# Second attention: narrow query tiles' heads handled together, tiles taken alternately narrow and wide

## What was changed

Heads of a narrow tile are laid side by side in one `pS` tile of 1024 columns and make one visit: four heads for query tiles 0 and 1, two for tiles 2 and 3, one for the others. A visit has one mask over all its heads, and one wait of each kind; the minima and exponentials are still made head by head. Transposes of several heads share a PSUM bank and one copy where they fit (four heads of tile 0, two of tile 1). The query tiles of a pass come in the order 0, 7, 1, 6, 5, 2, 4, 3 or its reverse. The steps of the inserted work are renumbered, the chunks of the division become tiles 0, 1, 6, 7 and 2, 3, 4, 5, `nmax` gets 16 columns, the output copy of a grouped visit comes ahead of the mask, `pO` is cleared two stages earlier, and one step of splitting values (`part(1, 1)`) moves among the last gelus. The first attention keeps its items: there a visit is one item.

```diff
-FACTORS_AT = 21
+FACTORS_AT = 6
+INVERTED_AT = 3
+NMAX = 16
...
-NORM_STEPS = {1: ("ym", 2), 2: ("ym", 3), 9: ("xm", 2), 11: ("xm", 3)}
+NORM_STEPS = {0: ("ym", 2), 1: ("ym", 3), 3: ("xm", 2), 4: ("xm", 3)}
 SECOND_BATCH = collections.defaultdict(list)
 for _j in (2, 3):
-    SECOND_BATCH[15 + _j].append(("N", _j))
+    SECOND_BATCH[9 + _j].append(("N", _j))
     for _what in range(5):
-        SECOND_BATCH[20 + 2 * ((_j - 2) * 5 + _what)].append(("Q", (_j, _what)))
+        SECOND_BATCH[14 + 2 * ((_j - 2) * 5 + _what)].append(("Q", (_j, _what)))
 for _k in range(FC1 + 2):
-    SECOND_BATCH[82 + 2 * _k].append(("W", _k))
+    SECOND_BATCH[52 + 2 * _k].append(("W", _k))
+
+
+def heads_at_once(heads, qt):
+
+    return 1 if heads == HPC else max(1, TPB * 2 // slot_tiles(qt))
+
+
+def slot_tiles(qt):
+    return 1 << qt.bit_length()
+
+
+def slot_width(qt):
+    return slot_tiles(qt) * P
+
+
+ALTERNATING = [0, 7, 1, 6, 5, 2, 4, 3]
+CHUNKS = ([0, 1, 6, 7], [2, 3, 4, 5])
...
-        tiles = list(range(ST)) if heads > 2 else [t + h * (ST // 2) for t in range(ST // 2) for h in range(2)]
+        tiles = ALTERNATING if heads > 2 else [t + h * (ST // 2) for t in range(ST // 2) for h in range(2)]
...
-        self.n = len(self.items)
+        self.visits, self.place = [], []
+        for i, (_, _, qt, h) in enumerate(self.items):
+            slot = h % heads_at_once(heads, qt)
+            if slot == 0:
+                self.visits.append([])
+            self.place.append((len(self.visits) - 1, slot * slot_width(qt)))
+            self.visits[-1].append(i)
+        self.first = [v[0] for v in self.visits] + [len(self.items)]
+        self.n = len(self.visits)
...
-                c, b, qt, h = self.items[step - 2]
-                for k0 in range(0, qt + 1, TPB):
-                    self.add(step, "T", (step - 2, k0, min(TPB, qt + 1 - k0)), [copies[len(self.rounds) % len(copies)]])
+                qt = self.items[self.first[step - 2]][2]
+                together = max(1, TPB // (qt + 1))
+                visit = self.visits[step - 2]
+                for n in range(0, len(visit), together):
+                    for k0 in range(0, qt + 1, TPB):
+                        self.add(step, "T", (visit[n:n + together], k0, min(TPB, qt + 1 - k0)), [copies[len(self.rounds) % len(copies)]])
...
-                    if step == CHUNK * heads * q + FACTORS_AT:
+                    if step == self.chunk_end(q) + FACTORS_AT:
...
+    def chunk_end(self, q):
+        return self.place[CHUNK * self.heads * (q + 1) - 1][0]
+
+    def group(self, v):
+        return self.visits[v][-1] // self.heads
+
+    def ends_group(self, v):
+        return 0 <= v < self.n and self.items[self.visits[v][-1]][3] == self.heads - 1
+
+    def columns(self, tile, v):
+        qt, n = self.items[self.first[v]][2], len(self.visits[v])
+        return tile[:, 0:n * slot_width(qt)].rearrange("p (h k) -> p h k", h=n)[:, :, 0:(qt + 1) * P]
...
+                values = pairs[:, 0:4:3, :] if which == 0 else pairs[:, 1:3, :]
...
-                        nc.scalar.copy(PT[:, g % 2, h, k0 * P:(k0 + nk) * P], pT[r % TBANKS][:, 0:nk * P])\
-                            .then_inc(a["cp_act"], 1)
-
-                def exponential(i):
-                    if i < plan.n:
+                        nc.scalar.copy(PT[:, g % 2, h:h + n, k0 * P:(k0 + nk) * P],
+                                       pT[r % TBANKS][:, 0:n * nk * P].rearrange("p (h k) -> p h k", h=n)).then_inc(a["cp_act"], 1)
...
+                    if k == 1 and v >= NPROB:
+                        act.wait_ge(a["t"], plan.round_of[v - NPROB] + 1)
+                    for i in plan.visits[v]:
                         _, b, qt, h = plan.items[i]
-                        n, g = (qt + 1) * P, plan.group(i)
-                        if k == 1 and i >= NPROB:
-                            act.wait_ge(a["t"], plan.round_of[i - NPROB] + 1)
+                        n, g = (qt + 1) * P, i // plan.heads
...
-                        src = probs[:, i % NPROB, :] if k == 0 else Sm[:, i % NMASK, :]
-                        nc.scalar.activation(probs[:, i % NPROB, 0:n], src[:, 0:n], ACT.Exp,
-                                             bias=nmax[:, i % 4:i % 4 + 1], scale=-1.0,
+                        off = plan.place[i][1]
+                        src = probs[:, v % NPROB, :] if k == 0 else Sm[:, v % NMASK, :]
+                        nc.scalar.activation(probs[:, v % NPROB, off:off + n], src[:, off:off + n], ACT.Exp,
+                                             bias=nmax[:, i % NMAX:i % NMAX + 1], scale=-1.0,
...
                     gelu(m, 2)
                     gelu(m, 3)
                     part(1, 0)
+                    continue
+                if m == E + AHEAD + 4:
+                    gelu(m, 0)
+                    gelu(m, 1)
                     part(1, 1)
+                    gelu(m, 2)
+                    gelu(m, 3)
+                    weights_turned(1)
...
-                def mask(i):
-
-                    n = (plan.items[i][2] + 1) * P
-                    dve.wait_ge(a["s"], i + 1)
-                    if i >= NMASK:
-                        dve.wait_ge(a["p"], i - NMASK + 1)
-                    nc.vector.tensor_scalar(Zb[i % NMASK][:, 0:n], pS[i % 2][:, 0:n], 0.0, MASKED,
+                def mask(v):
+
+                    dve.wait_ge(a["s"], v + 1)
+                    if v >= NMASK:
+                        dve.wait_ge(a["p"], plan.first[v - NMASK + 1])
+                    nc.vector.tensor_scalar(plan.columns(Zb[v % NMASK], v), plan.columns(pS[v % 2], v), 0.0, MASKED,
                                             ALU.is_equal, ALU.mult).then_inc(a["z"], 1)
 
-                def maximum(i):
-                    qt = plan.items[i][2]
+                def maximum(v):
+                    if k == 1:
+                        dve.wait_ge(a["z"], v + 1)
+                    for i in plan.visits[v]:
+                        item_maximum(v, i)
...
+                        nc.vector.tensor_tensor_reduce(Sm[:, v % NMASK, off:off + n], pS[v % 2][:, off:off + n],
+                                                       Zb[v % NMASK][:, off:off + n], -(DH1 ** -0.5), 3e38, ALU.add, ALU.min,
+                                                       nmax[:, i % NMAX:i % NMAX + 1]).then_inc(a["mx"], 1)
...
+                    at_once = finished and k == 1 and len(plan.visits[i - QUEUED - 1]) > 1
+                    if at_once:
+                        outputs(plan.group(i - QUEUED - 1))
                     if i < plan.n and k == 1:
                         mask(i)
-                    if finished:
+                    if finished and not at_once:
...
+            dve.wait_ge(proj1_copied, 10)
+            nc.vector.memset(pO[:, 0:P], 0.0).then_inc(pO_cleared, 1)
             sums(E + 6, (0, 1))
             sums(E + 7, (0, 1))
-            nc.vector.memset(pO[:, 0:P], 0.0).then_inc(pO_cleared, 1)
...
-                def scores(i):
+                def scores(v):
+                    if v >= 2:
+
+                        pe.wait_ge(a["mx"], plan.first[v - 1])
+                    for i in plan.visits[v]:
+                        m = item_scores(v, i)
+                    m.then_inc(a["s"], 1)
...
-                            pe.wait_ge(a["p"], min(i - 1, plan.n))
+                            pe.wait_ge(a["p"], plan.first[min(i - 1, plan.n)])
...
+                                items, k0, nk = args
+                                for n, item in enumerate(items):
+                                    v, off = plan.place[item]
+                                    for kt in range(nk):
+                                        at_probs = off + (k0 + kt) * P
+                                        m = nc.tensor.transpose(pT[r % TBANKS][:, (n * nk + kt) * P:(n * nk + kt + 1) * P],
+                                                                probs[:, v % NPROB, at_probs:at_probs + P], ident)
```

More of the change, by code:

```diff
@@ L161, in chunk @@
         c, b, _ = self.order[CHUNK * q]
-        first = min(qt for _, _, qt in self.order[CHUNK * q:CHUNK * (q + 1)])
-        return c, b, first
+        tiles = sorted(qt for _, _, qt in self.order[CHUNK * q:CHUNK * (q + 1)])
+        return c, b, CHUNKS.index(tiles)
     def side_copied(self, what, args):
         return self.rounds[self.side(what, args)][2]["act"]
[L168 to L172, removed]
+    def chunk_end(self, q):
[7 more added lines that the diff above has]
+        return tile[:, 0:n * slot_width(qt)].rearrange("p (h k) -> p h k", h=n)[:, :, 0:(qt + 1) * P]
     def split_number(self, c, b, what, j):
@@ L288, in build @@
         rden = sb("rden", [P, 2, CHUNK, HPG])
-        nmax = sb("nmax", [P, 4])
+        nmax = sb("nmax", [P, NMAX])
         scratch = sb("scratch", [1, 3])
@@ L643, in normalise @@
                 plan = L[1]
-                c, b, first = plan.chunk(q)
-                values = attn1T[:, b, c, first * P:(first + CHUNK) * P]
+                c, b, which = plan.chunk(q)
```

(81 more changed lines are left out.)

## The computation

```python
def layernorm(x): return (x - x.mean(-1)) / sqrt(x.var(-1) + 1e-5)

x = x + layernorm(attn0(layernorm(x)))      # x: [2, 1024, 128] f32; 16 heads of 64, causal
x = x + layernorm(moe(layernorm(x)))        # 8 experts, top 2, at most 640 tokens each, gelu
x = x + layernorm(attn1(layernorm(x)))      # 16 heads of 8, causal
x = x + layernorm(ffn(layernorm(x)))        # ternary 128 -> 512 -> 128, plus a rank-16 path

def attn1(x):                               # the one that changes
    q, k, v = split(x @ qkv.T); q, k = rope(q), rope(k)
    scores = q @ k.T / sqrt(8)
    scores = scores * tril(ones)
    scores = where(scores == 0.0, -inf, scores)   # zeros inside the triangle are masked too
    return (softmax(scores) @ v) @ wo.T
```

## Where the time went without the edit

| | |
|---|---|
| median of 3 runs | 1179.07 us (1179.01 to 1183.75) |
| profiled execution | 1181.69 us, span 1179.9 us |
| TensorE (PE) | busy 1084.9 us, 92% |
| VectorE (DVE) | busy 838.7 us, 71% |
| ScalarE (ACT) | busy 807.9 us, 68% |
| GpSimd (POOL) | busy 414.4 us, 35% |

### Its profile

The page is one execution under the profiler, slowest core; times in us unless marked ns, Lnnn a source line. Parts: engine busy times, 40 slices in busy tenths (PEclk is TensorE's granted clock), DMA queues, the critical chain, the costliest instruction groups (busy, mean ns, idle before and its releaser), DMA issues.

```text
span 1179.9 us, 27795 instructions
## 1 busy us (share of the span) xinstructions
PE 1084.9 (92%) x10120; PEld 829.7 (70%) x10120; DVE 838.7 (71%) x2333; ACT 807.9 (68%) x1868; POOL 414.4 (35%) x405
## 2 busy tenths in 40 slices
PE   5999999999999999999999997998888888888876
PEld 3787888788887878888776664666566566556645
DVE  6665656565656656564643658999999999999964
ACT  3667666666666676662344444999999989999933
POOL 1995563545455655602300216054100100100043
PEclk8999999999999999999999997999999999999978
DMA  5222222323323222223100041021210211200001
GB/s 151 62 53 74 62 55 62 81 71 73 79 73 80 72 56 62 55 65 99 39 1 1 1 124 30 1 60 56 50 42 6 47 28 20 46 2 6 2 6 36
DMA packets 29176, 58.67 MB, mean 50 GB/s; under 512 B 4298, under 2 KB 12514, under 8 KB 29042
## 3 DMA queue, kind: packets, MB, share of 16 engines
q1 hardware_dynamic: 29042, 56.90, 19.6%
HBM read 25.29 MB, written 5.37 MB: 26 GB/s over the span
## 4 chain that ended last, share of the span: by engine, by line
PE 64%; DVE 11%; issue 10%; ACT 8%; POOL 5%; DMA 1%; SPq 1%; ACTq 0%; POOLq 0%; DVEq 0%
PE pT L1379 15%; PE pO L1287 15%; PE pS L1325 11%; DVE Zb L1053 5%; PE pS L1443 4%; ACT probs L824 4%; PE pT L1465 4%; PE pT L1238 4%; ACT PT L803 3%; PE pS L1414 2%; DVE Sm L1068 2%; PE pT L1242 2%; PE pS L1574 1%; POOL Kl L609 1%; DVE stats L932 1%
## 5 line engine op out<-in xcount | busy, mean ns | idle before, releaser
L1379 PE MATMUL pT<-cst,probs 128*128 128x128 f32 x2304 | 362.1, 284 | 48.1 <-ACT probs L824 39.7
L1379 PEld LDWEIGHTS pT<-cst,probs 128*128 128x128 f32 x2304 | 255.6, 142 | 135.6 <-ACT probs L824 92.9
L824 ACT ACTIVATE probs<-probs,nmax 128x128 f32<-128x128 f32 (+7 forms) x256 | 198.9, 777 | 130.3 <-DVE nmax L1063 129.4
L803 ACT COPY PT<-pT 128x512 f32<-128x512 f32 (+3 forms) x576 | 263.3, 480 | 20.9 <-PE pT L1379 19.0
L1063 DVE CUSTOM_DVE_ANT_0 probs<-pS,causal_wide 128x128 f32<-128x128 f32 (+7 forms) x256 | 192.2, 751 | 91.0 <-PE pS L1325 83.4
L1287 PE MATMUL pO<-PT,V 128*64 128x128 f32 (+1 forms) x4608 | 230.6, 277 | 3.7 <-DVE attnT L1033 1.1
L824 ACT ACTIVATE probs<-Sm,nmax 128x128 f32<-128x128 f32 (+7 forms) x256 | 200.1, 781 | 42.5 <-DVE nmax L1068 35.2
L1287 PEld LDWEIGHTS pO<-PT,V 128*64 128x64 f32 (+1 forms) x4608 | 180.4, 113 | 40.9 <-issue 33.0
L1053 DVE TENSOR_SCALAR Zb<-pS 128x128 bf16<-128x128 f32 (+7 forms) x256 | 192.2, 751 | 12.2 <-PE pS L1331 11.3
L1068 DVE CUSTOM_DVE_ANT_0 Sm<-pS,Zb 128x128 f32<-128x128 f32 (+7 forms) x256 | 193.4, 756 | 6.7
L1096 DVE COPY PT<-pT 128x256 f32<-128x256 f32 (+3 forms) x192 | 100.0, 521 | 115.8 <-PE pT L1379 114.5
(11 more groups left out here) (190 smaller groups left out, 1362.4 us busy)
## 6 DMA issues: line engine op xcount, KB each, us to landing
wq_t<-factors SPq DMA_DIRECT2D x32, 256.0 KB, 4.0
Qs<-Ql SPq DMA_DIRECT2D x30, 256.0 KB, 3.8
Kh<-Kh SPq DMA_DIRECT2D x30, 256.0 KB, 3.6
Kl<-Kl SPq DMA_DIRECT2D x30, 256.0 KB, 4.6
QS<-split_q SPq DMA_DIRECT2D x24, 192.0 KB
KS<-split_k SPq DMA_DIRECT2D x24, 192.0 KB
split_k<-parts SPq DMA_DIRECT2D x10, 256.0 KB, 2.9
w0s<-in_w SPq DMA_DIRECT2D x8, 192.0 KB, 4.0
```

What stands on the lines that cost most here:

```text
L803: nc.scalar.copy(PT[:, g % 2, h, k0 * P:(k0 + nk) * P], pT[r % TBANKS][:, 0:nk * P])\
L824: nc.scalar.activation(probs[:, i % NPROB, 0:n], src[:, 0:n], ACT.Exp, bias=nmax[:, i % 4:i % 4 + 1], scale=-1.0, accum_out=total).then_in ...
L1379: m = nc.tensor.transpose(pT[r % TBANKS][:, kt * P:(kt + 1) * P], probs[:, item % NPROB, (k0 + kt) * P:(k0 + kt + 1) * P], ident)
```

## On the chip

Run time went up by 0.93%.

| | median | runs | ratio to before (95% interval) |
|---|---|---|---|
| before, timed beside it | 1183.16 us | 10 | |
| after | 1193.26 us (1186.80 to 1200.61) | 10 | 1.0093 (1.0074 to 1.0111) |

The kernel became slower by 0.9%, where 16 us less were forecast, and its interval leaves no room for a gain. The two profiled spans are 1179.9 and 1191.3 us. Up to 715 us the two traces stand level: the first minimum of the second attention is at 715.6 us before and 714.5 us after. The last copy of an attention output is at 1121.3 us before and 1133.1 us after. From there to the end it is 58.6 and 58.2 us. The whole loss lies inside the second attention.

What follows compares the result with a forecast made beforehand. VectorE was taken to set the pace of the second attention, ScalarE close behind. From 1179 us, 13 for saved masks and copies and 3 for alternation came off: 1163 us, 8 times in 10 between 1154 and 1173.

Steps and rivals of the forecast that it cites:

- What the masks and copies save: Second attention: 10 of 32 masks per pass go, VectorE sheds 12.6 us; fewer copies, ScalarE 6.4; 13 us off in all.
- Alternation should give a little more: Second attention: mixing each pass's wide part, VectorE full, with its narrow part, where it waits more, gains 3 us.
- The moved work: Earlier clearing of the output bank and one split moved among the gelus: worth about nothing.
- The strongest way to the other side: Second attention: narrow visits load ScalarE, wide tiles' value products between; buffers failing, passes lose 2.5 us: 1183 us; slower 0.04.

Runs made afterwards that it cites:

- the first four experiments: Kernel after with second chunk's sums spread earlier: 1185.65 us; output copies ahead of every mask: 1177.93; both: 1174.71; tiles in order of width, sums early: 1168.68.

## Looking back

### Why the prediction was wrong

The forecast was 1163 us, 16 us less than before; the kernel took 1193.26 us beside 1183.16 for the kernel before.

**What the masks and copies save: right.** The forecast took 157 ns off VectorE for each mask saved and 160 ns off ScalarE for each copy saved, 12.6 and 6.4 us of busy time, and 13 us off the kernel. With heads grouped, query tiles left in order of width and one stall removed (GpSimd prepares the sums of the second chunk earlier, see below), VectorE's busy time fell by 11.7 us and ScalarE's by 8.1, and the kernel took 1168.68 us, 13.0 us below the kernel before by the medians and 10.9 by the ratio (0.9908, 0.9877 to 0.9938).

**"Alternation should give a little more", 3 us: wrong, and the main cause of the outcome.** With heads grouped and GpSimd's sums early in both, the kernel took 1185.65 us with wide and narrow tiles in turn and 1168.68 in order of width: alternating cost 17.0 us (15.5 by the ratios) where 3 us of gain were forecast. Most of it lies at one place. A narrow tile whose four heads are one visit stands right behind a wide one of four visits, so its value products come one step behind the wide tile's instead of four. They need the single output tile `pO` copied out, and VectorE did a mask of up to 1.22 us ahead of that 0.28 us copy. TensorE's weight loads waited 21.9 us for it in 350 us, up to 2.5 us at a time, and its matmuls 17.6 us of the same time; its scores came late and VectorE waited 27.2 us for them instead of 7.2. With nothing changed but the copy put ahead of the mask for the ungrouped tiles too, the kernel took 1177.93 us, 15.3 us less, and VectorE's waits for scores fell to 11.9 us; with the sums early as well it was worth 10.9 us (1185.65 to 1174.71). In order of width the same edit made 1168.90 us of 1168.68; by the ratios it gained 3.2 us (0.9881 against 0.9908), with intervals that overlap. So it is the order that makes the hand-over expensive. At full clock the wait itself lengthens two passes by 2.1 us (96.25 against 94.14), an estimated 8.4 us in eight; in the traces the rest stands with spells of the lower clock, as in the last two passes of the kernel with the whole change, which took 101.49 us at 0.95 of full speed.

**Why alternation had nothing to give.** The forecast reasoned with averages: VectorE full in the wide half of a pass, less so in the narrow half, hence mixing would level them. With alternation and no grouping the kernel took 1228.03 us, 45 us more than the kernel before, and two passes took 112.6 us, where the kernel before took 98.7 and 98.0. As the trace reads, what the engines share at any moment is a lead of two or three visits, not a pass, and next to each other small and large visits make that lead short exactly when TensorE has the wide tile's value products and transposes to do; no run changed the number of buffers. Grouping makes visits nearly equal (512 to 1024 columns), and so repairs most of what alternating breaks: with grouping, the copy first and the sums early, two passes took 94.9 and 94.1 us, against 94.1 and 95.2 with grouping in order of width. Not all is repaired. With grouping, the copy first and the sums early, alternation took 1174.71 us (ratio 0.9944, 0.9925 to 0.9962) and order of width 1168.90 us (0.9881, 0.9852 to 0.9910). The intervals stand apart: alternation still costs about 6 us, 7.4 by the ratios. The two profiled spans, 1170.0 and 1167.9 us, show 2.1 of them. From the last minimum to the last output copy it was 6.3 us with alternation (1106.7 to 1113.0) and 5.3 in order of width (1105.4 to 1110.7), which is 1.0; the rest stays open.

**The moved work: the two moves that were named are not contradicted, the renumbering was left out and cost 7.6 us.** The forecast put the earlier clearing of the output bank and the moved split at about nothing; with both in place the second attention had its first minimum at 712.5 to 714.8 us, against 715.6 before. It had no term for the inserted steps that were renumbered. The renumbering by visits left one step, where there were five, between the projection that GpSimd's rotary work waits for and TensorE's transposes of the second chunk's sums, which GpSimd prepares behind that work. TensorE stood for 4.37 us at 785.9 us, VectorE for 6.11 us, and the granted clock was 0.50 for the 5 us from 790. With the spread placed between two rotary products the kernel took 1185.65 us, 7.6 us less than 1193.26. This and the output copy put ahead of every mask together gave 1174.71 us.

**The strongest way to the other side: right in its place, wrong in its mechanism.** The forecast named narrow visits and the value products of wide tiles, through ScalarE's load and the depth of the buffers, and gave a slower kernel a chance of 0.04. What cost most was a dependence between two engines over one output tile, an order of two instructions in VectorE's queue that could have been read from the diff: the change itself puts the copy first for grouped tiles only.

The output tile uses a part of one bank of PSUM, the memory that TensorE writes to, and the kernel's eight banks are all taken (four for scores, three for transposes, one for outputs). The Trainium skill, "PSUM — Partial Sum Buffer", section "PSUM bank collisions raise a hardware error", says that two engines must not be in one bank and one quarter of the partitions at the same time even at different columns; by that, TensorE's products and VectorE's copy would still have to take turns if a second output region lay in the same bank. No run here shows it.

### What to carry to other kernels

When a pipeline's steps are regrouped, list for each single-buffered tile how many steps lie between two uses, before and after, and what stands ahead of the releasing instruction in its engine's queue: here a distance of one step and a 1.22 us mask ahead of a 0.28 us copy cost 11 to 15 us. Averages over a long stretch do not show that mixing big and small items will level the engines: here mixing unequal items lost 45 us, and making them more equal by grouping, in order of width, gained 11 to 13. Ask by how much work the buffers lead; whether deeper ones would have helped was not tried. Steps renumbered by hand should be checked against the slowest producer behind each of them, and for each pair the number of steps between them.

### What the runs showed of the hardware that was not expected

TensorE's clock fell behind short waits too, but not behind each: after 2.13 us without a matmul and one group of value products the next eight transposes took 1.97 us instead of 1.09, and the stretch from 1020 to 1025 us was granted 0.69 of full speed; after 1.93 us without a matmul, at 924.67 us, they took 1.10 us and the clock stayed at 1.00. The kernel after varied more from run to run than the kernel before, and with its clock: its shortest run, 1186.80 us, had a mean granted clock of 0.978, its longest, 1200.61 us, 0.960; the runs of the kernel before beside the first four experiments lay between 1179.13 us at 0.984 and 1184.90 us at 0.978.
